# Graph attention: a second tile in f16 halves, PSUM read directly by the scaling, all row-sum additions on GpSimd

### Which function is being tuned?

```python
Wh = jnp.einsum('bnf,of->bno', h, W)
ei = Wh @ a1
ej = Wh @ a2
att = ei[:, :, None] + ej[:, None, :]
att = _bn(att, g1, b1)
att = jnp.where(att >= 0, att, ALPHA * att)
att = _bn(att, g2, b2)
att = jax.nn.softmax(att, axis=2)
att = att * adj
h_prime = jnp.einsum('bij,bjo->bio', att, Wh)
h_prime = _bn(h_prime, g3, b3)
```

### What was edited?

- Tiles 1 and 5 of a graph are done in f16 halves instead of tile 1 alone.
- e is no longer copied to PSUM (`place_e`); `logits` reads it from SBUF. The freed PSUM becomes a third region for the products.
- `take` is gone: `norm` reads the product from PSUM, scales it with the inverses and writes SBUF; a region is free once `norm` has read it.
- All additions for the row sums are on GpSimd.
- The ring of exponentials has 4 buffers instead of 3, that of masked tiles 6 instead of 4; the results have two buffers of one region each.
- The orders of all engines are written anew as loops; TensorE does the first three tiles of a graph for one half of the features, then for the other.

```diff
-SPLIT = (1,)
+SPLIT = (1, 5)
...
-    PR, YR, MR, HALF = 3, 3, 4, 512
-    LAG = 4
+    PR, YR, MR, UR, HALF = 4, 3, 6, 2, 512
+    REGIONS, AHEAD = 3, 3
...
+        regions = [p_u[:, 0, :], p_u[:, 1, :], p_v[:]]
+        region = lambda b, o: regions[(b * KD + o) % REGIONS]
...
+            def product(b, t, o):
                 g = b * T + t
+                if t == 0 and o == 0:
+                    after(e, wh_loaded[b % 2], (b // 2) * 16)
                 if t == 0:
-                    after(e, wh_loaded[b % 2], (b // 2) * 16)
+                    after(e, norm_done, b * KD + o - REGIONS + 1)
...
+            for b in range(B):
+                for o in range(KD):
+                    for t in range(AHEAD):
+                        product(b, t, o)
+                products(b, 3)
+                products(b, 4)
+                products(b, 5)
+                sums(b)
+                products(b, 6)
+                if b == B - 1:
+                    spread_last()
+                products(b, 7)
...
-                e.wait_ge(e_placed, b + 1)
-                e.scalar_tensor_tensor(y[:, g % YR, :], p_e[:], al[:, t, b:b + 1], y[:, g % YR, :],
+                e.scalar_tensor_tensor(y[:, g % YR, :], eb[b % 2][:], al[:, t, b:b + 1], y[:, g % YR, :],
                                        ALU.mult, ALU.add).then_inc(y_done, 1)
...
             def norm(b, o):
...
-                e.wait_ge(rinv_loaded, 16 * (b + 1))
-                e.wait_ge(u_taken, b * KD + o + 1)
...
-                    e.tensor_tensor_reduce(u_of(b)[:, o, :], u_of(b)[:, o, :], rinv_all[:], 1.0, 0.0, ALU.mult, ALU.add,
+                    e.tensor_tensor_reduce(u_of(b, o), region(b, o), rinv_all[:], 1.0, 0.0, ALU.mult, ALU.add,
                                            sum3[:, o, b - 1:b]).then_inc(norm_done, 1)
...
+            for b in range(B):
+                logits(b, 1)
+                mask(b, 0)
+                logits(b, 2)
+                mask(b, 1)
+                invert(b - 1)
+                logits(b, 3)
+                mask(b, 2)
+                low(b, 1)
+                logits(b, 4)
+                mask(b, 3)
+                logits(b, 5)
+                mask(b, 4)
+                norm(b - 1, 0)
+                logits(b, 6)
+                mask(b, 5)
+                norm(b - 1, 1)
+                if b == 1:
+                    first_centre()
+                logits(b, 7)
+                mask(b, 6)
+                low(b, 5)
+                logits(b + 1, 0)
+                mask(b, 7)
```

More of the change, by code:

```diff
@@ L271, in parts_free @@
         e.wait_ge(wh_done, B * G)
-    def banks_taken(e):
-        e.wait_ge(low_done, B)
     def a_products(e):
@@ L323, in nodes_programs @@
                 weight_parts=weight_parts, columns=columns, h_values=h_values, turned_high=turned_high, take=take,
-                banks_taken=banks_taken, parts_free=parts_free, a_products=a_products, turn=turn, ef=ef, wh_pair=wh_pair, wh_low=wh_low)
+                parts_free=parts_free, a_products=a_products, turn=turn, ef=ef, wh_pair=wh_pair, wh_low=wh_low)
     return step
@@ L370, in tables_programs @@
     pms = banks["turned"][0].rearrange("p k n -> p (k n)").rearrange("p (b t c) -> p b t c", b=B, t=T)
-    y, p_e = first_logits["y"], first_logits["p_e"]
-    e_placed, relu_done, y_done = (first_logits[n] for n in ("e_placed", "relu_done", "y_done"))
+    y = first_logits["y"]
+    relu_done, y_done = first_logits["relu_done"], first_logits["y_done"]
     bends_ready, rises_ready = sem("b_bends_ready"), sem("b_rises_ready")
@@ L492, in first_bends @@
     def first_bends(e):
-        nodes["banks_taken"](e)
         e.wait_ge(ahead["e_loaded"][0], 16)
-        e.activation(p_e[:], ahead["eb"][0][:], ACT.Copy).then_inc(e_placed, 1)
         e.wait_ge(bends_ready, 2)
@@ L751, in vector @@
         e.wait_ge(rises_ready, 1)
-        e.wait_ge(e_placed, 1)
         for t in range(FIRST_LOGITS):
             e.wait_ge(relu_done, t + 1)
-            e.scalar_tensor_tensor(y[:, t, :], p_e[:], al[:, t, 0:1], y[:, t, :], ALU.mult, ALU.add).then_inc(y_done, 1)
+            e.scalar_tensor_tensor(y[:, t, :], ahead["eb"][0][:], al[:, t, 0:1], y[:, t, :], ALU.mult, ALU.add).then_inc(y_done, 1)
     return dict(sync=sync, gpsimd=gpsimd, vector=vector, load_cols=load_cols, sum_e=sum_e, sum_squares=sum_squares, turn_tau=turn_tau,
@@ L764, in front_block @@
         ps = lambda name, shape: ctx.enter_context(nc.psum_tensor(name, shape, F32))
-        pair = first_logits["p_e"][:].rearrange("p (k n) -> p k n", k=2)
+        pair = first_logits["p_v"][:].rearrange("p (k n) -> p k n", k=2)
         banks = {"turned": [ps(f"a_turned{k}", [P, 2, 512])[:] for k in range(2)], "products": pair, "last": ps("a_pw2", [P, 512])[:]}
@@ L1267, in attend_block @@
         rinv_all = sb("c_rinv_all", [P, N], F32)
-        us = [sb(f"c_us{q}", [P, KD, N], F32) for q in range(2)]
+        us = sb("c_us", [P, UR, N], F32)
         in_x = [early["zx"][0][:], early["zx"][1][:], early["x1"][:],
@@ L1271, in attend_block @@
         late_values = lambda b: in_x[b - (B - 6)]
-        u_of = lambda b: early["own"][b] if b < OWN else us[b % 2]
+        u_of = lambda b, o: early["own"][b][:, o, :] if b < OWN else us[:, (b * KD + o) % UR, :]
         st3, mv3 = sb("c_st3", [P, KD, 2, 6], F32), sb("c_mv3", [P, KD, 2], F32)
@@ L1276, in attend_block @@
         sum3, square3 = sb("c_sum3", [P, KD, B - 1], F32), sb("c_square3", [P, KD, B - 1], F32)
-        unread = sb("c_unread", [P, 2, N], BF16)
+        unread = sb("c_unread", [P, N], BF16)
         sc3 = sb("c_sc3", [P, 6, KD], F32)
@@ L1280, in attend_block @@
         p_u = ps("c_p_u", [P, KD, N], F32)
-        p_e = first_logits["p_e"]
+        p_v = first_logits["p_v"]
+        regions = [p_u[:, 0, :], p_u[:, 1, :], p_v[:]]
+        region = lambda b, o: regions[(b * KD + o) % REGIONS]
         p_z = ps("c_p_z", [P, 512], F32)
         const_loaded = sem("c_const_loaded")
-        e_placed, relu_done, y_done = (first_logits[n] for n in ("e_placed", "relu_done", "y_done"))
+        relu_done, y_done = first_logits["relu_done"], first_logits["y_done"]
         exp_done = sem("c_exp_done")
@@ L1288, in attend_block @@
         pth_done, ptl_done = sem("c_pth_done"), sem("c_ptl_done")
-        pv_done, u_first, u_taken = sem("c_pv_done"), sem("c_u_first"), sem("c_u_taken")
+        pv_done, u_first = sem("c_pv_done"), sem("c_u_first")
         sum_done, rinv_done, rows_ready, pick_zero, pick_ready = (sem(f"c_{n}") for n in ("sum_done", "rinv_done", "rows_ready", "pick_zero", "pick_ready"))
@@ L1313, in store_late, with store_inverse, spread_inverse @@
                 e.dma_start(wh_dram[(b + 2) % B], late_values(b)).then_inc(wh_stored[2], 16)
-            def spread_inverse(b):
+            def store_inverse(b):
                 e.wait_ge(rows_ready, b + 1)
                 e.dma_start(z_dram[b].rearrange("t n -> (t n)").rearrange("(a n) -> a n", n=ZN), rinv_rows[0:P:8, :]).then_inc(rows_stored, 16)
+            def spread_inverse(b):
                 e.wait_ge(rows_stored, 16 * (b + 1))
@@ L1324, in _ @@
                 b, t = graph_tile(g)
-                if t == 1 and b >= 1:
-                    spread_inverse(b - 1)
+                if t == 2 and b >= 1:
+                    store_inverse(b - 1)
                 if g + ADJ < TILES:
@@ L1329, in _ @@
                     load_adj(g + ADJ)
-                if t == T - 1 and b + 2 < B:
-                    e.wait_ge(relu_done, g + 1)
-                    e.wait_ge(e_placed, b + 1)
-                    load_e(b + 2)
+                if t == 2 and b >= 1:
+                    spread_inverse(b - 1)
+                if t == 3 and 1 <= b < B - 1:
+                    e.wait_ge(y_done, b * T)
+                    load_e(b + 1)
                 if (b, t) in LATE_STORES:
@@ L1340, in _ @@
                         e.wait_ge(stored, n * 16)
-                if t == 4 and 1 <= b < B - 1:
+                if t == 6 and 1 <= b < B - 1:
                     e.wait_ge(pv_done, b * T)
@@ L1377, in _ @@
                 e.memset(pick[:, c, 8 * c:8 * c + 1], 1.0).then_inc(pick_ready, 1)
-            for i in range(B + LAG):
-                add(i - 1, 6)
+            for i in range(B):
                 add(i, 1)
                 add(i, 2)
+                add(i, 3)
                 add(i, 4)
+                add(i, 5)
+                add(i, 6)
+                add(i, 7)
                 if 2 <= i < 2 + OWN * (T - 1):
@@ L1401, in products @@
                     e.wait_ge(mask_done, g + 1)
-                for o in range(KD):
[L1403 to L1418, removed]
+                own = slice(o * P, (o + 1) * P)
+                if is_split(g):
+                    s = splits(g) % 2
+                    terms = [(whs[b % 2][:, t, w, own], p[:, s, half(h)], h)
+                             for w, ps_ in ((0, (pth, ptl)), (1, (pth,))) for p in ps_ for h in range(2)]
+                else:
```

(235 more changed lines are left out.)

4 lines of the change are left out of this document (removed).

### What did one profiled run look like?

One profiled execution on the slowest core, in us unless ns is written; L12 is line 12 of the kernel. 1 busy time (PEld: TensorE's weight loads), 2 busy tenths in 40 slices (PEclk: granted clock), 3 DMA queues, 4 the chain that ended last, 5 costly groups with the idle time before them and its releaser, 6 DMA issues. The chain is left out here.

```text
span 937.7 us, 15625 instructions; the slowest of 8 cores (927.4 to 937.7 us)
## 1 busy us (share of the span) xinstructions
PE 860.2 (92%) x6000; PEld 524.4 (56%) x6000; DVE 782.3 (83%) x1216; ACT 661.7 (71%) x774; POOL 297.4 (32%) x176
## 2 busy tenths in 40 slices
PE   2789999873989999999999999999949999999998
PEld 2689998761434444444444444444525665766787
DVE  4888958998999999999999999999487765868852
ACT  2788966985778888999888899888254152444640
POOL 2334310002525344434434444344120113323420
PEclk9999999755999999999999999999959999999999
DMA  8398625461787777988888887777050001203001
GB/s 224 101 285 268 226 92 179 145 182 65 249 269 241 227 242 246 292 247 248 251 256 243 269 254 251 228 224 246 9 124 1 23 2 68 91 23 114 1 24 68
DMA packets 59033, 159.29 MB, mean 170 GB/s; under 512 B 5584, under 2 KB 28624, under 8 KB 55376
## 3 DMA queue, kind: packets, MB, share of 16 engines
q1 hardware_dynamic: 56368, 154.11, 51.0%
q0 software_dynamic: 2592, 4.20, 3.4%
HBM read 145.51 MB, written 16.97 MB: 173 GB/s over the span
## 5 line engine op out<-in xcount | busy, mean ns | idle before, releaser
L1413 PE MATMUL c_p_u<-c_masked,wh 128*128 128x512 f32 x904 | 398.6, 598 | 5.9 <-DVE c_masked L1658 5.9
L1413 PEld LDWEIGHTS c_p_u<-c_masked,wh 128*128 128x128 f32 x904 | 171.4, 191 | 212.4 <-issue 196.0
L1362 POOL TENSOR_TENSOR c_acc<-c_acc,c_prob 128x1024 f32<-128x1024 f32 x48 | 136.6, 2845 | 188.7 <-ACT c_prob L1508 137.6
L1508 ACT ACTIVATE c_prob<-c_y,exp_bias,bend_sign 128x1024 f32<-128x1024 f32 x128 | 156.2, 1231 | 21.4 <-DVE c_masked L1658 12.3
L1645 DVE SCALAR_TENSOR_TENSOR c_y<-c_p_e,line_scale,c_y 128x1024 f32<-128x1024 f32 x127 | 157.0, 1266 | 10.3 <-ACT c_y L1490 9.7
L1658 DVE TENSOR_TENSOR c_masked<-c_prob,adjr 128x1024 f32<-128x1024 f32 x128 | 159.7, 1267 | 0.4 <-issue 0.4
L1490 ACT ACTIVATE c_y<-eb,relu_bias,relu_scale 128x1024 f32<-128x1024 f32 x125 | 152.4, 1232 | 1.6
L1362 POOL TENSOR_TENSOR c_acc<-c_prob 128x1024 f32<-128x1024 f32 x16 | 42.6, 2664 | 60.4 <-ACT c_prob L1508 60.4
L1362 DVE TENSOR_TENSOR c_acc<-c_acc,c_prob 128x1024 f32<-128x1024 f32 x48 | 58.5, 1219 | 1.0 <-ACT c_prob L1508 0.9
L2020 POOL TENSOR_TENSOR adjr<-adjr,d_kept 128x1024 f32<-128x1024 f32 x16 | 40.0, 2516 | 56.4 <-DMA adjr<-in_adj 56.2
L1545 ACT ACTIVATE c_us<-c_p_u 128x1024 f32<-128x1024 f32 x26 | 26.6, 1024 | 23.4 <-PE c_p_u L1413 23.4
(11 more groups left out here) (477 smaller groups left out, 1752.1 us busy)
## 6 DMA issues: line engine op xcount, KB each, us to landing
adjr<-in_adj_t SPq DMA_DIRECT2D x128, 512.0 KB, 6.8
wh<-wh_dram SPq DMA_DIRECT2D x14, 1024.0 KB, 9.9
wh_dram<-d_adjt SPq DMA_DIRECT2D x10, 1024.0 KB, 6.5
d_zx<-in_x SPq DMA_DIRECT2D x8, 1024.0 KB, 8.9
eb<-e_dram SPq DMA_DIRECT2D x16, 512.0 KB, 5.6
adjr<-in_adj SPq DMA_DIRECT2D x16, 512.0 KB, 3.3
c_rinv_all<-z_dram SPq DMA_DIRECT2D x15, 512.0 KB, 4.9
b_tb<-tau_dram SPq DMA_DIRECT2D x9, 512.0 KB, 4.8
```

The lines of the kernel that those rows point to most:

```text
L1362: e.tensor_tensor(acc[:, b % 2, :], first, prob[:, g % PR, :], ALU.add).then_inc(acc_done, 1)
L1413: mm = e.matmul(p_u[:, o, half(h)], w, p, start=(t == 0 and n < 2), stop=(t == T - 1 and n >= len(terms) - 2), skip_group_check=True)
L1508: e.activation(prob[:, g % PR, :], y[:, g % YR, :], ACT.Exp, bias=shift[:, t, b:b + 1], scale=sg[:, t:t + 1]).then_inc(exp_done, 1)
```

### How fast was the old version?

| | |
|---|---|
| time, median of 3 runs | 936.02 us (935.47 to 937.64) |
| span of the profiled execution, slowest core (core 7) | 937.7 us |
| busy: PE, DVE, ACT, POOL | 860.2 (92%), 782.3 (83%), 661.7 (71%), 297.4 us (32%) |
| attention products in f32, 904 records | 398.6 us |
| attention products in f16 with the high half as input, 120 records | 33.3 us |
| row-sum additions on GpSimd, 64 | 136.6 + 42.6 us, 2845 and 2664 ns each |
| row-sum additions on VectorE, 48 | 58.5 us, 1219 ns each |
| granted TensorE clock, mean of the cores | 0.952 to 0.959 |

### Faster or slower?

The kernel now needs 15.1% more time.

The changed kernel took 1076.18 us (median of 4 runs, 1074.82 to 1078.99) against 936.17 us: the ratio is 1.1505, 95% interval [1.1477, 1.1533]. It is 140 us slower where 13 us less were forecast. Some executions of any of these kernels run at a lower granted clock and some per cent longer; each ratio here compares the others alone.

The account below looks back on a forecast made before the run. The prediction took TensorE to bound the attention stage before and after: 15 graphs saving 0.91 us each give 13.6 us, perhaps less a microsecond at the first and last graph. It forecast 923 us, range 917 to 933.

Parts of the forecast that it names:

- a second tile in f16 halves: Attention on TensorE: one more tile in each of 15 graphs goes from 3.50 to 2.59 us, giving 26.8 us a graph.
- the rest only has to keep out of its way: Other engines in attention: VectorE at 24.4 us and GpSimd at 19.9 us a graph stay below TensorE's 26.8 us.
- The danger that was named: PSUM regions wait for sums, inverses and scaling: 1 to 2 us to spare; 3 us late would give about 945 us.
- The expected gain: TensorE in attention, if it stays full: 15 x 0.91 = 13.6 us saved, almost all reaching the end.

### Why was the prediction wrong?

**What was right.** The prediction said that TensorE set the pace before (it was busy for 268.69 of 270 us in the steady stretch), at 27.7 us a graph, and that a second tile in f16 halves would bring this to 26.8 us. With six of GpSimd's seven additions a graph cut to 16 columns, a graph without a wait took 26.56 us from sums to sums, against 27.40 us in the kernel before. So the mechanism holds, and the saving was 0.84 us a graph where 0.91 was put: 3.50 us for a plain tile was read from records that overlap, and from start to start it is 13.83 us for four, 3.46 us.

**The step that failed.** It said that VectorE would have 20 operations of 1.22 us in a graph, 24.4 us, and that GpSimd, with 19.9 us of additions, had room below the pace: "the rest only has to keep out of its way". Each engine was costed alone, with lengths taken from a kernel in which an addition seldom held VectorE up (6 of 128 masks); even there GpSimd's 2.85 us was a mean that held waiting, as an addition alone takes 2.36 us. After the change the logits took 2023 ns instead of 1266, the masks 1804 instead of 1267 and the subtractions 2213 instead of 1215. VectorE was busy for 418.70 of 420 us and became the engine that sets the pace, at about 36 us a graph (573.4 us from the first exponential to the last of 16 graphs) where TensorE had set it at 27.40.

**The main cause.** The kernel lost its 140 us because a VectorE instruction that reads two tensors from SBUF and a GpSimd addition do not run at the same time: whichever comes second stands until the first has ended, up to 2.2 us for VectorE. In the trace after, all 111 long operations of VectorE (over 1.4 us) ended 1.08 or 1.09 us after the end of an addition, and, with the last 1.05 us of each VectorE operation and the last 2.2 us of each addition taken as work, not one of the 285 logits, masks and subtractions worked beside an addition. The change made both sides of this worse. It moved the logits' second input from PSUM to SBUF, so that nearly all of VectorE's work can be held up; that alone, done to the kernel before, took 1043.85 us, 109 of the 140 us. And it raised GpSimd's additions from 64 to 112; that alone took 979.48 us, 44 us more. These two prices are 153 us together, more than the whole loss, so they do not simply add up; and the change has other parts, of which the new order of the operations was not run by itself. The proof from the other side is the changed kernel with six of seven additions 16 columns wide, all waits and orders kept: 937.55 us, level with before, and all three kinds of operation back at medians of 1.2 to 1.3 us.

**The danger that was named.** The prediction's way to the other side was the chain from the sums over the inverses to a free PSUM region, with 1 to 2 us to spare and 945 us if it failed. (Its own terms, 1 to 2 us more than the saving in each of 15 graphs, give 951 to 966 us.) In the trace after, TensorE does wait for the scaling, 52.7 us in total, and 48.4 us more for the subtractions, but VectorE itself hardly idles: the wait is a symptom of a VectorE that is late with everything. With the additions narrow 10.2 us of the wait for the scaling were left on the slowest core, 4.06 us of them in one early graph, where the inverses landed 3.42 us too late and the graph took 33.32 us. So the spare time was there in most graphs and not in all.

**The expected gain.** 13.6 us were expected of the second f16 tile; 15 times the 0.84 us measured would be 12.6 us. With the additions narrow the kernel is level with before (0.9999 [0.9973, 1.0024]), though its cores are earlier by the median (927.6 and 926.2 us on the two dies, against 930.5 and 931.3). On the slowest core the gain of the graphs that take 26.56 us is used up by that one graph of 33.32 us and by six of 26.97 to 28.63 us. How much of those six is the scaling and how much the one full addition a graph was not separated.

**What the trace of before could have told.** Shortest, median and longest ns of the masks and of the additions on GpSimd in the kernel before:
```profile
L1658 DVE TENSOR_TENSOR c_masked<-c_prob,adjr x128: 1208/1217/3366, 226.6 to 667.0; 128x1024 f32<-128x1024 f32 x128
L1362 POOL TENSOR_TENSOR c_acc<-c_acc,c_prob x48: 2357/3063/3226, 231.4 to 658.3; 128x1024 f32<-128x1024 f32 x48
```
GpSimd's additions took between 2357 and 3226 ns, and a single mask 3366 ns at a median of 1217. An operation of one shape with such a spread is probably waiting for something. And in the timeline the additions lie beside the logits in pairs, 2.47 us, which read PSUM.

### What carries over to other kernels?

Before moving an operand from PSUM to SBUF, or work from VectorE to GpSimd, count how many VectorE instructions will then have two SBUF inputs while GpSimd works: each meeting costs up to a whole GpSimd instruction, and "GpSimd has room" is no argument where VectorE is close to the pace. Where both must work, give GpSimd openings at least as long as its instruction, of VectorE operations that read PSUM; the kernel before had them, and that they would mend the changed one was not tried. Look at the shortest and longest duration of a shape, not at its mean: a second cluster can be a wait that the list of waits doesn't show.

### What did the runs show of the hardware?

- The hold-up lasts until the other instruction has ended, in both directions. In each of these kernels some VectorE operation with two tensors in SBUF, 1.21 to 1.28 us alone, had a longest of 3.37 to 3.43 us, and GpSimd's addition of 2.36 us mostly showed 3.1 to 3.5 us after the change, up to 4.34. The profile books it as busy time; no idle time and no releaser names it. With e in PSUM the logits' longest stayed at 1.28 to 1.29 us beside 112 additions, with a scalar operand and one tensor still read from SBUF. The Trainium skill, "SBUF — State Buffer", section "Who interferes with whom", states this rule: an instruction of VectorE with two SBUF inputs contends with a GpSimd instruction that reads SBUF, and the loser blocks fully. The traces agree, with the 3.36 us of the logits beside the 3.12 us addition.
- An addition of 16 columns took 219 ns at the shortest on GpSimd, but a median of 1017 and at most 2459 ns: the rest can be waiting for VectorE's operation in front of it.
- TensorE's granted clock was lower where it stood idle. The granted clock over the steady stretch was 1.00 before and 0.91 after, and products appear at both levels, 2.4 and 1.2 GHz: one and the same record takes 592 or 1222 ns. After a wait for VectorE, four of them took
```profile
535.24 3.59 PE L1413 MATMUL c_p_v<-c_masked,wh 128*128 128x512 f32 x4 [2.62 <-DVE c_sum L1591]
```
  where undisturbed ones take 1.88 us. As VectorE had hardly any idle time, this was not what set the time here. That TensorE's lower clock was never part of the cause was read from the traces and not tried by itself.
